# Attention and mixture of experts on one core: the value products run one step later

**Profile.** The page is one execution under the profiler, slowest core; times in us unless marked ns, Lnnn a source line. Parts: engine busy times, 40 slices in busy tenths (PEclk is TensorE's granted clock), DMA queues, the critical chain, the costliest instruction groups (busy, mean ns, idle before and its releaser), DMA issues. The chain is left out here.

```text
span 963.9 us, 25881 instructions
## 1 busy us (share of the span) xinstructions
PE 857.2 (89%) x8697; PEld 649.5 (67%) x8697; DVE 789.2 (82%) x2143; ACT 731.9 (76%) x1926; POOL 758.3 (79%) x464
## 2 busy tenths in 40 slices
PE   3689999998998999999999999999996689999995
PEld 1456766776676667677666767676674567788884
DVE  3799888988988998898899889888996687666663
ACT  3678888888888888889988888989894456544442
POOL 3599889988988998899889889988899087255554
PEclk9799999999999999999999999999997799999998
DMA  8333333344343334443433333343374223233330
GB/s 276 66 67 68 89 79 88 87 109 93 84 97 75 75 78 107 90 93 78 99 67 68 89 67 80 79 104 82 80 225 158 66 65 105 72 39 43 44 45 8
DMA packets 75008, 84.03 MB, mean 87 GB/s; under 512 B 13312, under 2 KB 61440, under 8 KB 74624
## 3 DMA queue, kind: packets, MB, share of 16 engines
q1 hardware_dynamic: 68240, 78.16, 33.2%
q0 software_dynamic: 6640, 4.22, 3.3%
HBM read 18.39 MB, written 11.70 MB: 31 GB/s over the span
## 5 line engine op out<-in xcount | busy, mean ns | idle before, releaser
L569 ACT ACTIVATE probs<-masked,negmax 128x128 f32<-128x128 f32 (+3 forms) x512 | 286.2, 561 | 69.9 <-DVE negmax L736 68.0
L736 DVE CUSTOM_DVE_ANT_0 masked<-ps_s,causal,exp_down 128x128 f32<-128x128 f32 (+3 forms) x512 | 268.3, 543 | 16.7 <-PE ps_s L994 15.1
L744 DVE TENSOR_TENSOR pt_lo<-ps_pt,pt_hi 128x384 f16<-128x384 f32 (+1 forms) x384 | 229.4, 597 | 54.3 <-ACT pt_hi L578 51.0
L1017 PEld LDWEIGHTS ps_o<-v_parts,pt_hi 128*128 128x128 f16 x2560 | 140.3, 98 | 110.3 <-DVE pt_lo L744 62.4
L994 PE MATMUL ps_s<-stack 128*128 128x128 f16 (+3 forms) x1024 | 203.4, 301 | 4.5 <-DMA stack<-halves 4.2
L578 ACT CAST pt_hi<-ps_pt 128x384 f16<-128x384 f32 (+1 forms) x384 | 193.8, 505 | 14.9 <-PE ps_pt L1003 12.6
L1003 PE MATMUL ps_pt<-ident,probs 128*128 128x128 f32 x1280 | 203.4, 273 | 0.0
L1017 PE MATMUL ps_o<-v_parts,pt_hi 128*128 128x64 f16 x2560 | 164.3, 193 | 34.4 <-DVE pt_lo L744 31.7
L1003 PEld LDWEIGHTS ps_pt<-ident,probs 128*128 128x128 f32 x1280 | 160.5, 141 | 38.1 <-ACT probs L569 1.2
L430 POOL TENSOR_TENSOR rot<-prod 128x1024 f32<-128x1024 f32 x62 | 146.3, 2360 | 49.5 <-issue 47.1
L415 POOL TENSOR_TENSOR prod<-k_half,rope 128x1024 f32<-128x1024 f32 x64 | 149.8, 2365 | 22.7 <-ACT k_half L542 13.4
(11 more groups left out here) (188 smaller groups left out, 1901.1 us busy)
## 6 DMA issues: line engine op xcount, KB each, us to landing
stack<-halves SPq DMA_DIRECT2D x512, 96.0 KB, 2.2
we_raw<-w_experts_dram SPq DMA_DIRECT2D x8, 768.0 KB, 6.6
routed<-zero_row SPq DMA_DIRECT2D x13, 193.5 KB, 3.2
rows<-routed SPq DMA_DIRECT2D x39, 64.5 KB, 1.9
xn<-xn_t SPq DMA_DIRECT2D x9, 256.0 KB, 2.7
xt_all<-xt SPq DMA_DIRECT2D x9, 256.0 KB, 2.7
rope<-rope_dram SPq DMA_DIRECT2D x1, 2048.0 KB, 10.7
xt_raw<-xt_all SPq DMA_DIRECT2D x8, 256.0 KB, 3.0
```

Source lines behind the costliest of these rows:

```text
L569: last = nc.scalar.activation(probs[u][:, cols], masked[u][:, cols], ACT.Exp, bias=negmax[:, par, i, h:h + 1], scale=-1.0, accum_out=rowsu ...
L736: last = nc.vector.tensor_tensor_reduce(out=masked[u][:, cols], in0=ps_s[:, j % 2, cols], in1=causal[:, SEQ - P * (i + 1):], scale=exp_dow ...
L744: nc.vector.tensor_tensor(pt_lo[u][:, :, :].rearrange("p k q -> p (k q)"), ps_pt[:, j % 2, 0:len(UNITS[u]) * P], pt_hi[u][:, :, :].rearran ...
L1017: last = nc.tensor.matmul(out, pt[:, blk, :], v_parts[:, par, v, k, h * DHEAD:(h + 1) * DHEAD], start=(k == 0 and pt is pt_hi[u] and v == ...
```

**Starting point.**

| | us |
|---|---|
| median of 3 runs | 965.86 (962.95 to 966.12) |
| profiled execution, its own time | 965.75 |
| its span | 963.9 |
| PE busy | 857.2 (89%) |
| DVE busy | 789.2 (82%) |
| POOL busy | 758.3 (79%) |
| ACT busy | 731.9 (76%) |
| `probs` (L569) on ACT, idle before it for DVE's `negmax` | 68.0 |
| `pt_lo` (L744) on DVE, idle before it for ACT's `pt_hi` | 51.0 |
| value products (L1017), PE idle for DVE's `pt_lo` | 31.7 |

**Task.**

```python
# x: (8, 512, 128) f32; 16 heads of 64; 8 experts, inner width 512
def _L0_attn_ref(x, Wq, bq, Wkv, bkv, Wo, bo):
    q = x @ Wq + bq
    kv = x @ Wkv + bkv
    k, v = jnp.split(kv, [H * DQK], axis=-1)
    q = _rope(q.reshape(b, s, H, DQK).transpose(0, 2, 1, 3))
    k = _rope(k.reshape(b, s, H, DQK).transpose(0, 2, 1, 3))
    v = v.reshape(b, s, H, DV).transpose(0, 2, 1, 3)
    scores = jnp.einsum('bhqd,bhkd->bhqk', q, k) * (1.0 / np.sqrt(DQK))
    scores = jnp.where(causal[None, None], scores, -jnp.inf)
    probs = jax.nn.softmax(scores, axis=-1)
    out = jnp.einsum('bhqk,bhkd->bhqd', probs, v)
    return out.transpose(0, 2, 1, 3).reshape(b, s, H * DV) @ Wo + bo
...
x = x + _L0_attn_ref(_layernorm(x), ...)
x = x + _L0_ffn_ref(_layernorm(x), ...)   # shared expert plus the top-1 expert of each token
```

**Patch.** The value products of step n move to step n+1, behind that step's scores, transposes and chunk; those of the last step run after the loop. DVE scales a group's second outputs in step 1 of the next group and no longer in step 0, and PE turns them (OT1) in slot 3 and no longer in slot 2. The chunks BACK and LN2 take slot 2 in return. The first outputs are scaled (in step 11) and turned (in slot 1) where they were.

```diff
-SLOT_OF = {QB: 0, OT0: 1, OT1: 2, BACK: 3, LN2: 3, QA: 4, KA: 5, KB: 6, WO: 7, LNT: 8, LG: 8, V01: 9, V23: 10}
+SLOT_OF = {QB: 0, OT0: 1, BACK: 2, LN2: 2, OT1: 3, QA: 4, KA: 5, KB: 6, WO: 7, LNT: 8, LG: 8, V01: 9, V23: 10}
@@ vector engine, batch
-                        if t == 0:
+                        if t == 1:
                             normalise(g - 1, 1)
@@ tensor engine, batch
-                        values(n, j, g)
+                        if n > 0:
+                            values(n - 1, j - 1, g if t else g - 1)
@@ tensor engine, after the loop over the batches
+            values(BATCH * BSTEPS - 1, BSTEPS - 1, NG * BATCH - 1)
```

**Outcome.** New time over old: 1.0042, so close to no change.

The changed kernel takes 969.53 us (median of 12 runs, 967.75 to 972.02) against 965.99 us (12 runs, 962.95 to 967.80) for the kernel before: 0.42% slower, ratio 1.0042 with a 95% interval of 1.0027 to 1.0058. The prediction was 951 us.

The account below looks back on a forecast made before the run. It took attention as bound by no single engine, the rest being mutual waiting. 15 us less from late scores and transposes gave 965.9 - 15 = 951 us (1 us gain, under 1 us cost besides); range 932 to 966 us, 8 times in 10.

Parts of the forecast that it names:

- PE's wait of 47.5 us ahead of the value products: PE's weight loads wait for `pt_lo`, 47.5 us in 580 us, 57 us over attention; removed, but only partly on the path.
- Late scores and transposes: PE delays DVE and ACT by 11.1 and 9.6 us, 25 us over attention; about 60% returns, 15 us less.
- that loop: DVE and ACT: ACT waits 53.3 us for `negmax`, DVE 43.5 us for `pt_hi`; the change leaves it alone.
- Scaling in step 1: Scaling the second outputs in step 1 takes DVE work off step 0, where the q products lie; 1 us gained.
- the strongest way to a slower kernel: Step 11: DVE's scaling waits up to 0.4 us per group for later value products; 13 us more, 979 us; slower: 0.12.

**Why the prediction failed.**

**What sets the measured time.** The kernel is slower by 0.42% (969.5 against 966.0 us) because the scaling of a group's second outputs was moved from step 0 to step 1. In step 0 it had filled the moment in which DVE waits for ScalarE's high half `pt_hi`. Without it DVE stands idle there (0.27 us in every fourth group, about 0.13 us in the others), in a stretch of each group in which DVE bounds the pace. With the scaling alone put back into step 0 the kernel took 964.7 us. With the scaling left in step 1 and the q products moved into the gap it took 963.9 us. Both remove the idle moment; the second leaves PE waiting for the scaled outputs (14.5 us in 580 us of the run, where the changed kernel has 24.3 us). So that wait is not the cause, and in the changed kernel DVE is never idle in the steps 1 to 3 around it.

Where a group's time went, in us from the start of one `pt_lo` to the next, averaged over the 24 groups of the six middle batches:

| kernel | steps 0, 1 | 2 to 5 | 6, 7 | 8 to 11 | group |
|---|---|---|---|---|---|
| before | 3.93 | 6.81 | 3.68 | 7.38 | 21.79 |
| changed | 4.19 | 6.79 | 3.59 | 7.35 | 21.92 |
| changed, scaling back in step 0 | 4.03 | 6.79 | 3.60 | 7.35 | 21.77 |
| changed, q products in the gap | 3.94 | 6.78 | 3.60 | 7.35 | 21.67 |
| only the value products moved | 4.03 | 6.81 | 3.58 | 7.35 | 21.77 |

**PE's wait of 47.5 us ahead of the value products, of which the prediction held a part to be on the path.** The wait was read rightly and did go, but nearly none of it was on the path. With the value products alone moved a step later the kernel took 964.8 us, a ratio of 0.9991 (0.9980 to 1.0001): no measurable gain. Of PE's 47.5 us, 41.6 us lay in DVE's steps 1 to 4, where DVE was idle for 0.01 us a group: in one group looked at it was busy 10.57 of 10.57 us from step 11 to step 5. Making DVE's work there lighter (0.94 us a group less by the instruction times) took 20.3 us off the kernel, to 944.6 us; on top of that, moving the value products again gave nothing, 945.1 us.

**Late scores and transposes cost 25 us, and 60% of it, 15 us, was to come back.** This is the step that failed. With the value products alone moved, these waits did halve, from 20.7 to 10.5 us in 580 us. But in the same stretch the waits of DVE and ScalarE for each other rose from 96.8 to 107.3 us, as much as the others fell. The prediction named that loop (row maximum, exponential, `pt_hi`, `pt_lo`) and then treated it as something that would keep its waits while others vanished. Step 7 shows the exchange: there DVE waits 0.14 us a group for scores where it waited 0.37 us, and 0.68 us for `pt_hi` where it waited 0.53 us. The last releaser of a wait is not its price: take it away and another one ends the wait, so that of the 0.23 us gone there 0.15 us came back. The term was put at 15 us. Steps 6 and 7 gave back 0.09 us a group, 3 us in all, and steps 0 and 1 took as much, since the scaling in step 0 now has to await value products of that same step. The kernel came out 1 us shorter, within the noise.

**Scaling in step 1 takes work off DVE's step 0, 1 us to the good.** The sign was wrong. The prediction counted work and not its place. In the changed kernel steps 0 and 1 together grew from 3.93 to 4.19 us, 0.26 us in each of 32 groups or 8 us; steps 6 and 7, where PE arrives earlier, gave some 3 us back. The measured difference is 3.5 us.

**In the strongest way to a slower kernel DVE waits in step 11 for value products, 13 us.** That wait did not come: DVE is idle in step 11 no longer than before. It came in a small way for the second outputs, where they are scaled in step 0 (0.09 us a group, 3 us). The changed kernel was slower by another path, the gap in step 0.

**The page.** The Trainium skill, page "Perfetto Trace Analysis", section "Optimization Strategy", says that a kernel can have several regimes with a different most-contended engine in each, and that gaps are to be looked for within a regime. The traces agree: in the kernel before DVE is busy 10.57 of 10.57 us in the first half of a group and 7.39 of 9.81 us in the second. The prediction rested on an average over both, PE 186 and DVE 180 of 200 us, and on waits summed over 580 us, and so did not see that most of PE's wait lies where DVE is hardly ever idle.

**What stays open.** Why the loop of DVE and ScalarE keeps its pace in steps 6 to 10 when scores and transposes come earlier was read from waits, not shown by a run of its own. Whether PE's wait would come to count with still less work on DVE in steps 11 to 3 was not tried.

**What to carry to other kernels.**

Cut the period of a pipelined loop into stretches and look in each for an engine with no idle time, before pricing a wait: a wait of another engine in that stretch is worth little or nothing, while a short idle moment opened on the saturated engine is paid for. Here, that was 0.26 us in steps 0 and 1 for a gap of 0.17 us on average. Before moving an operation on that engine, look at what it covers where it stands; work that fills a wait for a neighbour is free there, and moved away it leaves the wait open and has still to be done. Sums of waits say who came last, not what the end would gain, so after a removed wait look for the next releaser of the same instruction.

**What the runs showed of the hardware.**

A wait of PE of 1.95 us in a busy loop was followed by a drop of the granted clock, but only in half of the cases. With the scaling in step 1 and the value products in their old step, PE stood for 1.95 us at the same place in each group, with the clock at 1.00 before and during the wait. In 13 of the 26 groups between 120 and 700 us the clock then fell. In the one shown the wait ended at 396.61, the clock was 0.50 (1.2 GHz) from 397.10 and 1.00 again from 400.50, and three transposes took 0.84 us where they take 0.49 us at full clock. In the other 13 groups the clock stayed at 1.00. Of each four groups it always fell in the fourth, never in the second, and at times in the first and third. In the changed kernel the corresponding wait was 0.92 or 0.48 us, and the clock stayed at 1.00 after it in every group. So a loss expected as 4 to 14 us came out as 41 us. Groups in which the clock stayed at 1.00 took 0.6 to 0.7 us more than before, some 21 us over 32 groups (an estimate), and the other half goes with the clock. The Trainium skill, page "TensorE: Matmul & The Clock Gate", section "Part 1: The HAM clock gate", gives the same two levels, 1.2 and 2.4 GHz, and lets the engine's own activity choose between them. The trace agrees with the two levels, and each of these drops came after a stretch without a matmul; why only half of the equal waits were followed by one, no run here shows.
